# A graph attention layer: where the last body of the sort runs, who stores its last single rows, and when six node rows are gathered

## What was changed

The loop ends one body earlier (19 instead of 20), and the 48 units behind it are written out. The ranking's first phase takes five bodies instead of six, with 20 and 18 operations in a body instead of 17 and 15. Only tiles whose single rows all fit in the loop's steps are stored row by row, so the tile of unit 790 goes back to POOL's scatter and SyncE has no rows left behind its loop. The number of passes of each node tile (`more`) is written to memory and read back in the first units, not behind the sort. POOL gathers six node rows tiles (`AHEAD` is 6) at the end of the sort instead of four, and the attend stage no longer gathers the fifth and sixth behind its first records.

```diff
@@ -83,25 +83,30 @@
 COLUMNS = 102
-GREATER = 90
+OWN, OWN_PER_BODY = 100, 20
+GREATER, GREATER_PER_BODY = 90, 18
 PER_BODY = 17
-PHASES = (2, 8, 14, 20)
+PHASES = (2, 7, 13, 19)
 AHEAD = RB + 2
...
 BODY = 40
+LOOPED = BODY * PHASES[-1]
 SINGLE = (0, 10, 20, 30)
 FIRST_SINGLE = 2
-SINGLE_UNITS = [BODY * b + first for b in range(NCH // BODY) for i, first in enumerate(SINGLE) if len(SINGLE) * b + i >= FIRST_SINGLE]
+ACT_FROM, ACT_STEPS = 13, 10
+SINGLE_UNITS = [BODY * b + first for b in range(NCH // BODY) for i, first in enumerate(SINGLE)
+                if len(SINGLE) * b + i >= FIRST_SINGLE and BODY * b + first + ACT_FROM + ACT_STEPS <= NCH]
 BY_ACT, BY_SP = 80, 48
...
 STAGE, FETCH, SP_FROM = 6, 7, 9
-ACT_FROM = 13
 WINDOWS = 4
 ROW_BYTES = ROW * 4
-assert PER_BODY * (PHASES[1] - PHASES[0]) == COLUMNS and SMAX + 2 < TOP < GREATER == 15 * (PHASES[1] - PHASES[0])
+assert OWN_PER_BODY * (PHASES[1] - PHASES[0]) == OWN >= NB and SMAX + 2 < TOP < GREATER == GREATER_PER_BODY * (PHASES[1] - PHASES[0])
+assert all(PER_BODY * (b - a) == COLUMNS for a, b in zip(PHASES[1:], PHASES[2:])) and BY_ACT == ACT_ROWS * ACT_STEPS
+assert min(SINGLE_UNITS) >= BODY // 2 and max(SINGLE_UNITS) + PU * (SP_FROM + BY_SP // SP_ROWS) <= NCH
 assert NCH % BODY == NU and BODY % NU == 0 and BY_ACT + BY_SP == P and BY_ACT % ACT_ROWS == 0 and BY_SP % SP_ROWS == 0
@@ -632,7 +637,7 @@
                 step(u, u % NU, u // NU)
-            for phase, (first, end) in enumerate(zip(PHASES, PHASES[1:]) if ranking else [(UNROLLED // BODY, NCH // BODY)]):
+            for phase, (first, end) in enumerate(zip(PHASES, PHASES[1:]) if ranking else [(UNROLLED // BODY, PHASES[-1])]):
                 if ranking:
@@ -642,17 +647,17 @@
                 ranking.enter(len(PHASES) - 1)
-            for u in range(NCH - NU, NCH):
+            for u in range(LOOPED, NCH):
                 step(u, u % NU, u // NU)
...
                 step(q, q % NPS, q // NPS)
-            with eng.Fori(UNROLLED // BODY, NCH // BODY) as it:
+            with eng.Fori(UNROLLED // BODY, PHASES[-1]) as it:
                 for k in range(BODY // PU):
                     step(BODY // PU * it + k, k % NPS, TURNS * it + k // NPS, k, it)
-            for q in range(NP - NPS, NP):
+            for q in range(LOOPED // PU, NP):
                 step(q, q % NPS, q // NPS)
@@ -781,19 +786,12 @@
                     singles(*in_body(q, BODY // PU, k, it))
+                    if it is None and q == 3 * NPS - 1:
+                        passes_to_dram(sp, 0)
+                    if it is None and q == 3 * NPS:
+                        passes_to_sbuf(sp, 0)
 
             pair_steps(sp, step)
-            if not general:
-                for q in range(NP, NP + BODY // PU):
-                    singles(*in_body(q, BODY // PU, None, None))
-                for u in range(NCH, NCH + BODY):
-                    for part in range(BY_ACT // ACT_ROWS):
-                        found = single_in(*in_body(u, BODY, None, None), 1, ACT_FROM + part)
-                        if found:
-                            i, first = found[0], ACT_ROWS * part
-                            sp.load(rows[0:ACT_ROWS], offset_row[i][0:1, first:first + ACT_ROWS])
-                            for r in range(ACT_ROWS):
-                                row_out(sp, rows[r], first + r, i, first_rows_out[i])
 
@@ -1136,7 +1134,7 @@
 
-        RANKED = 22
+        RANKED = 23
 
@@ -1157,10 +1155,10 @@
                 phase = self.phase
-                if phase == 0 and k % 2 == 0 and k < 30:
-                    self.greater_than(15 * it + k // 2, k // 2)
-                if phase == 0 and k % 2 == 1 and k < 2 * PER_BODY:
-                    self.own_greater(PER_BODY * it + k // 2, k // 2)
+                if phase == 0 and k % 2 == 0 and k < 2 * GREATER_PER_BODY:
+                    self.greater_than(GREATER_PER_BODY * it + k // 2, k // 2)
+                if phase == 0 and k % 2 == 1 and k < 2 * OWN_PER_BODY:
+                    self.own_greater(OWN_PER_BODY * it + k // 2, k // 2)
                 if phase == 1 and k % 2 == 0 and k < 2 * PER_BODY:
@@ -1179,6 +1177,7 @@
                 step(dve.memset(node_value[:, spare], 0.0))
+                step(dve.memset(before_own[:, spare], 0.0))
                 step(dve.memset(ones_f[:, :], 1.0))
@@ -1193,23 +1192,23 @@
             def own_greater(self, n, k):
-                self.dve.wait_ge(columns_counted, 2 * COLUMNS * self.turn + 1 + n)
+                self.dve.wait_ge(columns_counted, (OWN + COLUMNS) * self.turn + 1 + n)
                 self.dve.scalar_tensor_tensor(scrap[2 + k % 2][:, 0:NB], own_key[:, 0:NB], own_key[:, bass.ds(n, 1)], ones_f[:, 0:NB],
...
                 dve = self.dve
-                dve.wait_ge(columns_counted, 2 * COLUMNS * self.turn + COLUMNS + len(scrap))
+                dve.wait_ge(columns_counted, (OWN + COLUMNS) * self.turn + OWN + len(scrap))
                 dve.wait_ge(ranking_copied, 2 * self.turn + 1)
...
             def above(self, n, k):
-                self.dve.wait_ge(columns_counted, 2 * COLUMNS * self.turn + COLUMNS + 1 + n)
+                self.dve.wait_ge(columns_counted, (OWN + COLUMNS) * self.turn + OWN + 1 + n)
                 self.dve.scalar_tensor_tensor(scrap[k % 4][:, 0:TOP], iota_f[:, 1:TOP + 1], key[:, bass.ds(n, 1)], above[:, 0:TOP],
...
                 dve, step = self.dve, self.step
-                dve.wait_ge(columns_counted, 2 * COLUMNS * (self.turn + 1) + len(scrap))
+                dve.wait_ge(columns_counted, (OWN + COLUMNS) * (self.turn + 1) + len(scrap))
                 columns = slice(0, COLUMNS)
@@ -1286,7 +1285,7 @@
                 ranking.enter(phase)
-                with dve.Fori(0, PHASES[1] - PHASES[0]) as it:
+                with dve.Fori(0, PHASES[phase + 1] - PHASES[phase]) as it:
                     for k in range(BODY):
@@ -1295,7 +1294,7 @@
             ranking.enter(2)
-            with pe.Fori(0, PHASES[1] - PHASES[0]) as it:
+            with pe.Fori(0, PHASES[3] - PHASES[2]) as it:
                 for k in range(BODY):
@@ -1339,12 +1338,13 @@
 
-        def passes_to_sbuf(sp, turn):
+        def passes_to_dram(sp, turn):
             sp.wait_ge(more_made, turn + 1)
             sp.dma_start(more_dram.rearrange("(b a) -> b a", a=1), more_i[:, :]).then_inc(more_out, 16)
+
+        def passes_to_sbuf(sp, turn):
             sp.wait_ge(more_out, 16 * turn + 16)
             sp.dma_start(more[:, :], row_of(more_dram)).then_inc(last_in, 16)
-            sp.wait_ge(last_in, 16 * turn + 16)
 
@@ -1415,7 +1415,9 @@
                 rows_part_out(sp, k)
+            passes_to_dram(sp, 1)
             passes_to_sbuf(sp, 1)
+            sp.wait_ge(last_in, 32)
             sp.wait_ge(qx_out, 2 * 16 * PARTS)
@@ -1433,7 +1435,7 @@
             load_loop(sp, False)
-            passes_to_sbuf(sp, 0)
+            sp.wait_ge(last_in, 16)
             sp.wait_ge(qx_out, 16 * PARTS)
@@ -1453,7 +1455,7 @@
 
-            for b in range(RB):
+            for b in range(AHEAD):
                 gather_first(b)
@@ -1698,8 +1700,6 @@
                 gather_rec(b)
-            for b in range(RB, AHEAD):
-                gather_node(b)
             for b in range(last_step):
...
                     i, s, k = b % 2, slots[b], on_pool[b]
```

## What the kernel has to compute

```python
qkv = x @ qkv_w + qkv_b                                   # 64 -> 32 + 32 + 64
qe = q[s] * scale + (edge_attr @ q_rpe_w + q_rpe_b).reshape(e, H, D)
ke = k[t] + (edge_attr @ k_rpe_w + k_rpe_b).reshape(e, H, D)
ve = v[t] + (edge_attr @ v_rpe_w + v_rpe_b).reshape(e, H, VD)
compat = jnp.einsum('ehd,ehd->eh', qe, ke)
m = jax.ops.segment_max(compat, s, num_segments=n)
ex = jnp.exp(compat - m[s])
den = jax.ops.segment_sum(ex, s, num_segments=n)
attn = ex / (den[s] + 1e-16)
msg = (ve * attn[..., None]).reshape(e, DIM)
out = jax.ops.segment_sum(msg, s, num_segments=n)
x = _layernorm(x + out, axis=-1)
```

## The kernel as it stood

| what | before |
| --- | --- |
| median time, us | 4699.67 |
| time of the profiled execution, us | 4702.94 |
| its span, us | 4700.9 |
| busy PE / DVE / ACT / POOL, us | 3885.3 / 4034.0 / 2807.3 / 3465.5 |
| granted TensorE clock, mean | 0.558 |

### Profiler output for the unedited kernel

How to read it: one execution, slowest core, us unless ns; L and a number is a source line. 1 busy time by engine, 2 the same in 40 slices (tenths; PEclk the granted TensorE clock), 3 DMA queues, 4 the chain that set the end, 5 groups by cost and what they waited for, 6 DMA issues and landing times. The chain is left out here.

```text
span 4700.9 us, 112490 instructions
## 1 busy us (share of the span) xinstructions
PE 3885.3 (83%) x18923; PEld 3543.9 (75%) x18923; DVE 4034.0 (86%) x18201; ACT 2807.3 (60%) x5386; POOL 3465.5 (74%) x3587
## 2 busy tenths in 40 slices
PE   7888878887888888888888888888889889659987
PEld 6887777787787777777787777877878778647665
DVE  7898889898898988888888888888989889659997
ACT  3666556665566666666666566665666566425566
POOL 1677777777777777777777777777777777747877
PEclk6555555555555555555555555555555555579999
DMA  7554555555454555555555455555555554779996
GB/s 197 156 143 138 127 137 138 127 149 133 137 136 130 144 135 128 138 136 135 136 128 144 135 134 139 130 137 136 135 137 138 135 131 137 139 266 377 357 335 236
DMA packets 360007, 752.82 MB, mean 160 GB/s; under 512 B 180494, under 2 KB 238827, under 8 KB 346087
## 3 DMA queue, kind: packets, MB, share of 16 engines
q1 hardware_dynamic: 225793, 391.01, 34.8%
q0 software_dynamic: 121024, 351.52, 21.8%
q10 hardware_dynamic: 12400, 2.60, 0.5%
HBM read 552.85 MB, written 187.79 MB: 158 GB/s over the span
## 5 line engine op out<-in xcount | busy, mean ns | idle before, releaser
L818 POOL DMA_INDIRECT rec_dram<-recs,place_i x3145 | 3027.4, 963 | 982.9 <-issue 936.9
L1007 PE MATMUL ps_feat<-w_in,edge_in 83*128 83x128 f32 x6464 | 1592.5, 428 | 143.0 <-ACT recs L1033 102.2
L989 PE MATMUL ps_look<-free_rec,lo_hotT 128*128 128x98 f32 x6464 | 1610.1, 431 | 3.8 <-ACT lo_hotT L1055 3.8
L1007 PEld LDWEIGHTS ps_feat<-w_in,edge_in 83*128 83x128 f32 x6464 | 1472.9, 333 | 157.4 <-issue 118.5
L860 DVE SCALAR_TENSOR_TENSOR matches<-ids_b,digit,ps_const 128x128 bf16<-128x128 int16 (+3 forms) x3232 | 1570.7, 541 | 10.7 <-issue 9.6
L989 PEld LDWEIGHTS ps_look<-free_rec,lo_hotT 128*128 128x128 f32 x6464 | 1474.2, 333 | 4.0 <-ACT lo_hotT L1055 4.0
L979 PE MATMUL ps_cnt<-hi_hot,lo_hot 128*128 128x98 bf16 x3232 | 415.2, 280 | 461.9 <-ACT free_rec L1106 316.7
L979 PEld LDWEIGHTS ps_cnt<-hi_hot,lo_hot 128*128 128x128 bf16 x3232 | 274.3, 133 | 644.5 <-ACT free_rec L1106 453.3
L870 DVE CUSTOM_DVE_ANT_0 picked<-hi_hot,ps_look 128x98 f32<-128x98 bf16 x3232 | 630.3, 251 | 143.9 <-issue 134.6
L1060 ACT ACTIVATE edge_in<-ids_b,minus_p 64x1024 f32<-64x1024 int16 x404 | 463.9, 1148 | 431.3 <-issue 424.6
L1033 ACT ACTIVATE recs<-ps_feat 128x512 f32<-128x512 f32 x808 | 482.1, 597 | 256.7 <-DMA rec_dram<-recs,place_i 154.8
(11 more groups left out here) (220 smaller groups left out, 2922.6 us busy)
## 6 DMA issues: line engine op xcount, KB each, us to landing
ids_b<-id_dram SPq DMA_DIRECT2D x404, 768.0 KB
rec_dram<-held ACTq DMA_DIRECT2D x6200, 0.4 KB
rec_dram<-held SPq DMA_DIRECT2D x3784, 0.4 KB
rec_dram<-recs,place_i POOLq DMA_INDIRECT x3145
edge_in<-in_attr SPq DMA_DIRECT2D x404, 72.0 KB
w_in<-kv_dram SPq DMA_DIRECT2D x404, 24.0 KB
qx_dram<-qx SPq DMA_DIRECT2D x7, 679.0 KB
kv_dram<-kvt SPq DMA_DIRECT2D x14, 336.0 KB, 3.7
```

Of the source, the lines that this page charges most:

```text
L818: pool.indirect_dma_start(rec_dram[:, :], bass.IndirectOffsetOnAxis(place_i[j][:, m:m + 1], 0), recs[j][:, m, 0:ROW], None).then_inc(scatt ...
L989: last = nc.tensor.matmul(ps_look[j % NS][:, m, 0:NB], lo_hotT[jp % 2][:, edges_of(j, m)], free_rec[j % 2][:, :], start=True, stop=True)
L1007: last = nc.tensor.matmul(ps_feat[j % 2][:, m, :], edge_in[jp][0:K_ROWS, tile], w_in[jp][0:K_ROWS, :], start=True, stop=True)
```

## Forecast, written ahead of the run

The prediction took POOL's scatters to pace the sort and SyncE's single rows and copies to set its end; 14.0 us from that end plus 4 us from early node rows made 18 us, so 4682 us, range 4673 to 4690.

## Timing with the edit

New time over old: 0.9947, so faster.

The changed kernel takes 4674.21 us, the median of five runs (4672.13 to 4676.92), where the kernel before takes 4699.67 us. The ratio is 0.9947, with an interval of 0.9936 to 0.9958: 25.5 us less. Measured again in a later set, the gain was 16.2 us (see the experiments). The profiled execution took 4673.64 us, with a span of 4671.9.

A forecast was written before the change was run, and what follows sets the result against it.

The forecast's parts named there:

- the end of the sort: Sort to attend stage: without SyncE's single rows and both copies behind them, the attend stage's first gather comes 14.0 us earlier.
- The exit: Leaving the sort for the attend stage: the same 5.7 us as before, putting the attend stage's first gather at 4132.2 us.
- The scatters' end: POOL's scatters in the sort: one more scatter (1.26 us), so they end at about 4117.9 us instead of 4116.6.
- Six node gathers: Attend stage's start: fifth tile's node rows, asked for in the sort, no longer hold POOL back; 4 us gained, between 0 and 9.
- The slower way: Sort: denser ranking phase or written-out last body puts VectorE behind POOL; about 4712 us; slower by over 0.2%, chance 0.04.

## Afterwards

### Why the prediction was right, and where it was off

**The main cause, the end of the sort.** The forecast was that the time ends 18 us lower, at 4682 us, and it ended 25.5 us lower, at 4674.2. The direction and the main cause were right: in the kernel before the change of stages was set not by POOL, which does the sort's scatters, but by SyncE, which had a serial chain behind its loop: 88 single rows in 43.2 us, then the write of the passes' numbers, the read back, and the block's exit, 15.9 us from the last row to the attend stage's first gather. POOL's last scatter was followed by that gather after 30.6 us before and after 10.1 us in the changed kernel, 20.5 us less, of a span that shrank by 29.0 us. POOL's two waits of 10.52 and 13.11 us became 0.30 each. In a second trace of the kernel before they were 10.93 and 13.41 us.

**The parts of the chain don't add.** Only the length of the chain beyond POOL's own work counts. With the copies alone moved to the head the kernel took 4685.25 us, 10.8 less than the 4696.07 beside it. With the rows alone taken away, the loop one body shorter as that needs, and the copies left at the end, it took 4676.35 us, 13.9 less than the 4690.24 beside it. The two together gave 14.7 us with four node gathers at the end of the sort, and 16.2 us with six (the whole change, beside the 4690.24). With no rows behind the loop the copies showed no cost: at the end 4673.53 us, in the head 4674.04. The rows in their turn showed none once the copies were gone and POOL had six gathers: put back so, the kernel took 4677.67 us, 18.4 less than the kernel before beside it. The forecast treated both as removed at once, which was right, and did not say which mattered.

**The exit, charged but hidden.** The forecast put the attend stage's first gather at 4132.2 us, 14.0 us earlier than before. It came at 4121.7, 24.5 us earlier. Of the 10.5 us between, 5.4 are the exit and 5.3 the end of the scatters (next paragraph). For leaving the sort and entering the attend stage the forecast charged 5.7 us, as measured in the kernel before from the landed copy to the first gather. This term was mis-sized, because POOL was idle at the exit before, so that its whole length showed. In the changed kernel POOL's sequencer went through it at 4116.2 to 4116.9 us, while its gathers, already queued, ran on to 4121.4 with 0.30 us between them: the exit added nothing to POOL's usual pace. The Trainium skill, in "Advanced Engine Details and Errata", section "Sequencer Loop", states that the sequencer pushes engine instructions into a queue and that others can be read and queued while it executes a control instruction, and under "Engine Queue Depths" that GpSimd's queue has 8 places. The trace agrees in kind: four gathers started after the sequencer had reached the exit. With the single rows put back beside six gathers, POOL idled 1.99 us at the exit instead of 0.30.

**The scatters' end.** The forecast let POOL's scatters end at 4117.9 us, one scatter later than before, and they ended at 4112.6, though they began 3.1 us later. From first to last they took 3989.3 us instead of 3996.3. The change isn't needed for that: a second trace of the kernel before had nearly the faster stretch as well (3991.3 us, a median of 958 ns, where the first had 962) and a span of 4700.4 us all the same. Whether the change has a part in it is open, since all six traces without rows behind the loop had 958 ns and only one of four with them. In the kernel before, the faster POOL of that second trace waited longer for SyncE. In the changed one POOL is the path, so that its rate now counts.

**Six node gathers.** The forecast gave 4 us, between 0 and 9, to the fifth and sixth tiles' node rows, beside 2.5 us charged for two more gathers at the end of the sort. The attend stage, from its first gather to the end, took 550.2 to 553.5 us in five traces with six gathers (mean 551.7) and 553.0 to 558.5 us in five with four (mean 555.7): 4.0 us, as forecast. With two gathers charged at 1.25 us each, little is left. In timed runs the kernel with six took 1.3 us less in one set and 2.8 us less in another, less than those runs can settle. The mechanism was seen: with four, in a kernel without the rows, POOL asked for the fifth tile's records 20.2 us behind the stage's first gather, having waited 10.07 us for node rows; with six, 11.8 us behind it. That the means differ by just the 4 us of the forecast is partly luck, since single traces of one kind differ by up to 5.5 us.

**The slower way.** The forecast's way to a slower kernel was that the ranking's denser first phase, or the written-out last body, brings VectorE behind POOL. It did not. The stretch of the scatters did not grow, and from 500 to 4000 us POOL was busy for 2655.29 us with 2768 instructions, against 2658.14 us with 2762 before.

**What stays open.** The forecast gain of 18 us lies between two measured ones, and which of them it met is partly luck. The gain was 25.5 us in the first comparison (0.9947, 0.9936 to 0.9958) and 16.2 us when the changed kernel was measured again (0.9963, 0.9949 to 0.9977). The changed kernel took 4674.21 and 4674.04 us. What differed was the kernel before, with 4699.67 and 4690.24. A variant that showed no difference to the changed kernel (copies at the end, 4673.53 us beside the 4690.24) had taken 4680.14 us on another chip, where the kernel before took 4696.07: both were some 6 us slower there, and the gains were 16.7 and 15.9 us. So a part of the spread goes with the set or the chip and not with the edit, and the changed kernel's own time may be as much longer on that chip, where it wasn't run. Another likely part is SyncE's queue of rows. Its last row was issued at 4130.2 and 4127.8 us in the two traces of the kernel before, and the attend stage's first gather followed 15.9 and 16.1 us behind its end. It was issued at 4121.4 and 4121.2 in two variants that keep the rows and have the copies in the head. Whether that is variation or those variants' code isn't shown, and no trace of one of the shorter executions of the kernel before was taken. Nor did any run have the shorter loop alone.

### What to carry to other kernels

At a barrier between stages, look at which engine leaves last and at all that stands in its queue, before asking what the busiest engine does. Work moved off a full engine to an idle one is free only as long as nobody waits for its last piece, and here a small round trip through memory behind that piece cost 10.8 us. Moving the round trip to where nobody waits for it is the smaller edit, and with that and enough queued work on the pacing engine the late pieces themselves showed no cost. When several items stand in series on such a queue, cost them against the next path's end and not one by one: here 10.8 and 13.9 us alone made 14.7 together. A block's exit cost the engine that was idle at it, and nothing seen the one that still had queued work.

### What the runs showed of the hardware

- A block's exit and entry overlapped with POOL's queued DMAs: its sequencer was through at 4116.9 us, its queued gathers of the sort ran until 4121.4.
- The indirect scatters of 128 rows of 416 bytes had one of two rates, a median of 958 or 962 ns. From first to last they took 3989.1 to 3991.3 us at the one and 3994.3 to 3996.3 us at the other. The same kernel had 962 in one trace and 958 in another.
- 88 DMAs of 416 bytes from SyncE's queue took 43.16, 43.20, 42.14 and 42.41 us in four traces, 0.48 to 0.49 us each. The copy of 98 numbers of 4 bytes to memory behind them was waited for 6.4 and 6.8 us in two traces, and its read back 3.4 and 3.6 us.
